# Projections in four 64 by 64 tile positions, half-height transposes, and a share of the scaling on GpSimd

### What is the reference?

```
a  = LN(transpose(z1))    # z1: group norm of x plus the first layer's output; [256, 256, 64]
b_ = LN(transpose(z2));   c = LN(transpose(z3))
z12 = lin(a,  l1) * sigmoid(lin(a,  g1))
z13 = lin(a,  l2) * sigmoid(lin(a,  g2))
p2  = lin(b_, l3) * sigmoid(lin(b_, g3))
p3  = lin(c,  l4) * sigmoid(lin(c,  g4))
t1 = einsum('bikc,bkjc->bijc', p2, z12)
t2 = einsum('bikc,bjkc->bjic', p3, z13)
z  = elu(sigmoid(lin(a, g5)) * lin(LN(t1 + t2), l5))
```

### What was edited?

A projection's product with 128 output pixels is cut in two with 64 each, written to partitions 0 to 63 and 64 to 127, so that the four pairs of (row half, pixel half) name four 64x64 positions of the array. The same is done in z12. From the second half of p2 on (z12 excepted), a transpose of 128x128 becomes two of 64 rows, whose outputs stand in banks 0 and 1; a unit then takes both banks, so its transposes wait for the copy of the unit before, and three buffers in place of two receive the copies. ScalarE copies unit u + 2 ahead of the sigmoid of unit u in these sets. In z13 and p3 GpSimd scales every unit whose number is divisible by 5 (past the first 12), and VectorE skips it.

```diff
--- before.py
+++ after.py
@@ -298,7 +298,9 @@
 
         def by_pool(unit):
 
-            return set_of(unit) in (P2, Z12) and unit not in BY_DVE
+            if set_of(unit) in (Z13, P3):
+                return unit - Z13 * UNITS_SET > SCALE_FIRST and unit % 5 == 0
+            return unit not in BY_DVE
 
         def shifts(unit):
 
@@ -350,6 +352,16 @@
 
             kt, i = unit // (UNITS_SET // 2), unit % (UNITS_SET // 2) * 2 * UNIT
             return view(A, kt * C * HALF + i, [[UNIT, 2], [HALF, C], [1, UNIT]])
+
+        def by_halves(unit):
+
+            return unit >= UNITS_SET // 2 and set_of(unit) != Z12
+
+        def turned_ap(unit):
+
+            if unit < UNITS_SET // 2:
+                return aT[unit % 2]
+            return (*aT, Z[:, 3 * NPX:3 * NPX + UNIT * TILE] if set_of(unit) == P2 else g5_out[2])[unit % 3]
 
         def unit_ap(unit, dims):
             return view(S[slot_of[chunk_of(unit)]], unit % CHUNK_UNITS * UNIT * TILE, dims)
@@ -535,10 +547,21 @@
                 def turn(unit):
 
                     scaled(pe, unit)
-                    wait(pe, evac, unit - 1)
                     x = unit_ap(unit, [[1, UNIT * TILE]])
+                    if not by_halves(unit):
+                        wait(pe, evac, unit if unit == UNITS_SET else unit - 1)
+                        for t in range(UNIT):
+                            ins = pe.transpose(bank[unit % 2][:, t * P:(t + 1) * P], x[:, t * TILE:(t + 1) * TILE], ident)
+                        ins.then_inc(turned, 1)
+                        return
+                    wait(pe, evac, unit)
                     for t in range(UNIT):
-                        ins = pe.transpose(bank[unit % 2][:, t * P:(t + 1) * P], x[:, t * TILE:(t + 1) * TILE], ident)
+                        for px in range(2):
+                            half_px = slice(px * C, (px + 1) * C)
+                            o = bank[px][:, t * C:(t + 1) * C]
+                            if set_of(unit) == Z13:
+                                o = view(bank[px], t * COLS, [[P, 2], [1, COLS]])
+                            ins = pe.transpose(o, x[half_px, t * TILE:(t + 1) * TILE], ident[half_px, half_px])
                     ins.then_inc(turned, 1)
 
                 def project(unit):
@@ -549,11 +572,11 @@
 
                     wait(pe, lin_r if unit < UNITS_SET // 2 else gated, free)
                     for t in range(UNIT):
-                        for h in range(2):
-                            half_rows = slice(h * C, (h + 1) * C)
-                            x = aT[unit % 2][half_rows, t * P:(t + 1) * P]
+                        for h, px in ((0, 0), (1, 1), (0, 1), (1, 0)):
+                            half_rows, half_px = slice(h * C, (h + 1) * C), slice(px * C, (px + 1) * C)
+                            x = turned_ap(unit)[half_rows, t * P + px * C:t * P + (px + 1) * C]
                             w = view(W_OF[s][half_rows, :], h * C, [[TILE, 2], [1, C]])
-                            o = ps[:, at + h * BANK + t * P:at + h * BANK + (t + 1) * P]
+                            o = ps[half_px, at + h * BANK + t * P:at + h * BANK + (t + 1) * P]
                             ins = pe.matmul(o, x, w, start=True, stop=True)
                     ins.then_inc(proj, 1)
 
@@ -564,11 +587,11 @@
                     pe.wait_ge(evac, UNITS_SET + 8 * (wb + 1))
                     pe.wait_ge(gated, free)
                     for t in range(2):
-                        for h in range(2):
-                            half_rows, parts = slice(h * C, (h + 1) * C), 3 - h
-                            x = zT[wb % 2][half_rows, (m + t) * P:(m + t + 1) * P]
+                        for h, px in ((0, 0), (1, 1), (0, 1), (1, 0)):
+                            half_rows, half_px, parts = slice(h * C, (h + 1) * C), slice(px * C, (px + 1) * C), 3 - h
+                            x = zT[wb % 2][half_rows, (m + t) * P + px * C:(m + t) * P + (px + 1) * C]
                             w = view(W_OF[Z12][half_rows, :], h * C, [[TILE, parts], [1, C]])
-                            o = ps[:, at + h * BANK + t * Z12_TILE:][:, 0:parts * C]
+                            o = ps[half_px, at + h * BANK + t * Z12_TILE:][:, 0:parts * C]
                             ins = pe.matmul(o, x, w, start=True, stop=True)
                     ins.then_inc(proj, 1)
 
@@ -698,16 +721,22 @@
 
                         dst = view(zT[wb % 2], e * UNIT * M, [[P, COLS], [M, UNIT], [1, M]])
                         src = view(bank[unit % 2], 0, [[1, COLS], [P, UNIT], [COLS, M]])
+                    elif not by_halves(unit):
+                        dst, src = turned_ap(unit), bank[unit % 2]
+                        if unit >= 2:
+                            act.wait_ge(proj, unit - 1)
                     else:
-                        dst, src = aT[unit % 2], bank[unit % 2]
+                        dst = view(turned_ap(unit), 0, [[P, UNIT], [C, 2], [1, C]])
+                        src = view(ps, 0, [[C, UNIT], [BANK, 2], [1, C]])
                         if s == Z13:
 
-                            dst = view(dst, 0, [[COLS, UNIT], [P, M], [1, COLS]])
-                            src = view(src, 0, [[P, UNIT], [COLS, M], [1, COLS]])
-                        if unit % UNITS_SET >= 2 or s == P3:
-                            act.wait_ge(proj, slots_of(unit - 2) + 1)
-                        elif s == Z13:
-                            act.wait_ge(g5_st[unit % 2], 16 * g5_stores(unit % 2))
+                            dst, src = turned_ap(unit), view(ps, 0, [[BANK, 2], [1, 2 * P]])
+                        if s == Z13 and unit % UNITS_SET < 3:
+                            act.wait_ge(g5_st[unit % 3], 16 * g5_stores(unit % 3))
+                        else:
+                            act.wait_ge(proj, max(slots_of(unit - 3) + 1, UNITS_SET // 2))
+                        if unit == UNITS_SET // 2:
+                            act.wait_ge(st_Z, 32 * len(X_Z))
                     act.activation(dst, src, ACT.Copy).then_inc(evac, 1)
 
                 def sigmoid(g):
@@ -798,11 +827,11 @@
                         copy_turned(half + m - MIXSLOTS + 2)
 
                 for u in range(half, UNITS_SET):
+                    copy_turned(u + 2)
                     if u == half + 2:
                         act.wait_ge(gn_var, 2)
                         act.activation(t_a, t_b, ACT.Sqrt).then_inc(gn_root, 1)
                     sigmoid(u)
-                    copy_turned(u + 2)
                 for e in range(2, 8):
                     copy_turned(UNITS_SET + e)
                 for wb in range(WB // 2):
@@ -821,9 +850,9 @@
                     act.wait_ge(tri, g + 1)
                     act.activation(group_ap(g), group_sums(g), ACT.Copy).then_inc(z_1, 1)
                 for u in range(Z13 * UNITS_SET, 4 * UNITS_SET):
-                    sigmoid(slots_of(u))
                     if u + 2 < 4 * UNITS_SET:
                         copy_turned(u + 2)
+                    sigmoid(slots_of(u))
 
                 for g in range(NTRI):
                     act.wait_ge(*((z_less, g + 1) if g < LATE_GROUPS else (z_2, g + 1)))
@@ -1099,8 +1128,9 @@
                     dve.tensor_tensor(z, z, view(rstd_dve, k * STEP_J, [[1, STEP_J], [0, C]]), ALU.mult).then_inc(u_sc, 1)
 
                 for u in range(2 * UNITS_SET):
-                    if SCALE_FIRST <= u + SCALE_LEAD < 2 * UNITS_SET:
-                        scale(Z13 * UNITS_SET + u + SCALE_LEAD)
+                    ahead = Z13 * UNITS_SET + u + SCALE_LEAD
+                    if SCALE_FIRST <= u + SCALE_LEAD < 2 * UNITS_SET and not by_pool(ahead):
+                        scale(ahead)
                     gate(Z13 * UNITS_SET + u)
```

### What does the profiler show before the change?

One profiled execution on the slowest core, in us unless ns is written; L12 is line 12 of the kernel. 1 busy time (PEld: TensorE's weight loads), 2 busy tenths in 40 slices (PEclk: granted clock), 3 DMA queues, 4 the chain that ended last, 5 costly groups with the idle time before them and its releaser, 6 DMA issues.

```text
span 491.3 us, 9664 instructions; the slowest of 8 cores (479.0 to 491.3 us)
## 1 busy us (share of the span) xinstructions
PE 410.8 (84%) x3472; PEld 320.2 (65%) x3472; DVE 369.0 (75%) x942; ACT 276.3 (56%) x574; POOL 272.8 (56%) x246
## 2 busy tenths in 40 slices
PE   0687754897999699898989899999999998992893
PEld 0266644332333588677768899888888887992892
DVE  2888887786999864797866620599999984799795
ACT  1055562274667666776657533666666664233694
POOL 0699592150516549949997000468777740760397
PEclk9997796698999789999989899999999998997898
DMA  8969993099999627289994100444444405507835
GB/s 226 329 239 295 342 337 131 0 262 324 289 310 295 231 64 281 96 267 316 338 322 165 44 0 1 161 133 149 163 173 173 158 17 105 155 0 179 250 141 202
DMA packets 48598, 94.12 MB, mean 192 GB/s; under 512 B 18724, under 2 KB 35494, under 8 KB 40872
## 3 DMA queue, kind: packets, MB, share of 16 engines
q1 hardware_dynamic: 27304, 72.54, 45.5%
q10 hardware_dynamic: 21248, 20.97, 13.4%
HBM read 68.34 MB, written 25.17 MB: 190 GB/s over the span
## 4 chain that ended last, share of the span: by engine, by line
PE 51%; DMA 13%; DVE 12%; POOL 12%; ACT 5%; issue 4%; SPq 1%; ACTq 1%; POOLq 0%; DVEq 0%
PE ps L557 18%; PE ps L541 12%; PE ps L582 8%; DVE arena L873 6%; PE ps L572 6%; DMA arena<-z 4%; DMA arena<-x 4%; PE ps L627 3%; POOL arena L492 3%; POOL arena L471 3%; POOL arena L468 3%; POOL arena L520 2%; DMA arena<-x_cols 2%; DMA arena<-matrices 2%; DMA x_rows<-arena 1%
## 5 line engine op out<-in xcount | busy, mean ns | idle before, releaser
L468 POOL TENSOR_TENSOR arena<-arena 128x512 f32<-128x512 f32 x126 | 145.1, 1167 | 163.4 <-DVE arena L891 83.0
L557 PE MATMUL ps<-arena 64*128 64x128 f32 x1536 | 116.9, 295 | 1.1 <-ACT arena L711 1.1
L557 PEld LDWEIGHTS ps<-arena 64*128 64x128 f32 x1536 | 98.2, 196 | 17.9 <-issue 16.1
L541 PE MATMUL ps<-arena 128*128 128x128 f32 x512 | 87.7, 298 | 19.4 <-ACT arena L711 13.2
L936 DVE TENSOR_TENSOR arena<-ps,arena 128x512 f32<-128x512 f32 x80 | 55.0, 688 | 50.5 <-ACT arena L719 49.8
L719 ACT ACTIVATE arena<-ps 128x512 f32<-128x512 f32 x96 | 57.4, 598 | 63.0 <-PE ps L557 50.6
L541 PEld LDWEIGHTS ps<-arena 128*128 128x128 f32 x512 | 57.7, 148 | 40.3 <-issue 22.1
L711 ACT ACTIVATE arena<-ps 128x512 f32<-128x512 f32 x128 | 75.8, 595 | 6.9 <-PE ps L541 6.5
L471 POOL TENSOR_TENSOR arena<-arena 128x512 f32<-128x512 f32 x62 | 66.7, 1076 | 4.9
L627 PE MATMUL ps<-arena 128*128 128x512 f32 x128 | 63.4, 640 | 6.7 <-ACT arena L783 6.4
L873 DVE BATCH_NORM_STATS2 arena<-arena 128x6 f32<-128x128 f32 x256 | 54.0, 279 | 14.9 <-DMA arena<-z 14.8
(11 more groups left out here) (116 smaller groups left out, 399.5 us busy)
## 6 DMA issues: line engine op xcount, KB each, us to landing
arena<-z SPq DMA_DIRECT2D x24, 1024.0 KB, 7.5
arena<-x SPq DMA_DIRECT2D x16, 1024.0 KB, 20.5
x_cols<-arena ACTq DMA_DIRECT2D x16, 512.0 KB, 4.5
x_rows<-arena ACTq DMA_DIRECT2D x16, 512.0 KB, 6.5
arena<-x_cols SPq DMA_DIRECT2D x8, 1024.0 KB, 8.2
arena<-x_rows SPq DMA_DIRECT2D x8, 1024.0 KB, 5.1
sg_d<-arena ACTq DMA_DIRECT2D x16, 256.0 KB, 7.8
arena<-x_cols SPq DMA_DIRECT2D x16, 256.0 KB, 6.0
```

Of the source, the lines that this page charges most:

```text
L468: pool.tensor_tensor(x, x, factor_ap(unit, shift_p, shift_3, shift_x), ALU.add).then_inc(shifted, 1)
L541: ins = pe.transpose(bank[unit % 2][:, t * P:(t + 1) * P], x[:, t * TILE:(t + 1) * TILE], ident)
L557: ins = pe.matmul(o, x, w, start=True, stop=True)
```

### What were the times without the change?

| | |
|---|---|
| median of 3 runs | 494.64 us (491.68 to 496.69) |
| profiled execution, its own time | 493.08 us |
| span of the profiled (slowest) core | 491.3 us (cores 479.0 to 491.3) |
| busy, share of the span | PE 84%, VectorE (DVE) 75%, ScalarE (ACT) 56%, GpSimd (POOL) 56% |
| chain that ended last, by engine | PE 51%, DMA 13%, DVE 12%, POOL 12%, ACT 5% |
| z13 and p3 in the trace | about 306 to 413 us, 64 units |

### Faster or slower?

New time over old: 1.0119, so slower.

The changed kernel takes 499.61 us (median of 4 runs, 497.37 to 502.02); the kernel before took 493.97 us beside it. The ratio is 1.0119, with a 95% interval of 1.0068 to 1.0169: slower by 1.2 per cent. Ratios leave out slow executions (a die ran longer at a lower granted clock, or the time lay over 1.5 per cent above the fastest), while a median in us is of all executions of its kernel. The slowest core of the profiled execution has a span of 495.6 us.

The account below looks back on a forecast made before the run. TensorE was taken to pace z13, p3 and p2's second half, then GpSimd with loads to bind z13 and p3. Gains of 7 and 2 us gave 494.6 - 9 = 485.5 us, 8 times in 10 between 473 and 510.

Parts of the forecast that it names:

- z12, where nothing was to change: In z12 GpSimd is busy 24.1 of 25 us and DMA 0.99, so no gain comes there.
- A unit of TensorE's work falls from 1.68 to 1.45 us: In z13 and p3: transposes fall from 0.58 to 0.45 us a unit, projections from 1.09 to 1.0.
- The gap between the records of one position that was to go: In projections: each position streams the same columns, four positions serve twice the records, and the gap between one position's records can go.
- The 68 ns a record that the prediction read: Projections before the change: 16 records in 1.09 us a unit, 68 ns apart, alternating between two row halves.
- Z13 and p3 take 1.57 us a unit because GpSimd and loads bind, a gain of 7 us: GpSimd's shifts 1.29 plus scalings 0.22 make 1.51; waiting for loads, 1.57, 0.11 less a unit over 64 units.
- VectorE, with four fifths of the scaling, takes 0.69 + 0.75 = 1.44 us a unit and does not bind: In z13 and p3: VectorE has 0.69 us for the gate and 0.8 x 0.94 for scaling, 1.44 a unit.
- The second half of p2 gives 2 us more: The second half of p2 is paced by TensorE too and gains 2 us more.
- The single-buffered transposes cost little, as ScalarE has time to spare: Where transposes take both banks: little cost, as ScalarE has 0.6 us a unit to spare.
- The way to the other side: Issue or weight-load time holds projection records at 45 ns: 2.0 us a unit, 80 units, 520 us; slower by over 1%: 0.27.

### Why was the prediction wrong?

The prediction said 485.5 us, faster by 9 us: 7 from z13 and p3, 2 from the second half of p2. Measured were 499.6 us against 494.0, slower. Z13 and p3 gained 4.4 us, the second half of p2 lost 7.4 and z12, where nothing was to change, 1.2.

**The main cause.** The four positions double the records of a projection, and beside the faster half-height transposes TensorE then stands still between its instructions. By all that the trace shows it asks for them faster than they arrive. With the projections put back to two positions of 64 by 128, and the rest of the change kept, the kernel took 485.2 us in place of 499.6, a ratio of 0.9836 to the kernel before in place of 1.0119. TensorE's idle time that no wait explains went from 11.2 us to 0.5. With the four positions alone in the kernel before, this idle time was 2.9 us, and the kernel's time did not change measurably (ratio 0.9976, 0.9916 to 1.0036).

That this idle time is the fetching of instructions rests on the trace: TensorE stops between products that wait for nothing, and all 73 gaps over 0.3 us end 1.27 to 1.69 us behind a packet of the instruction queue, though such packets come only every 6 us or so. The five such gaps of the two-position kernel end 1.21 to 1.51 us behind one, without four positions. It also rests on the rate. In z13 and p3 the idle time was 0.0 us at 24 records per us, 0.3 at 33, 0.0 at 39, 0.6 at 44 and 5.4 at 56. Two runs meant to bring the gaps back with more instructions in two positions slowed TensorE itself (65 ns for each idle wait; 2.03 us a unit with products cut in two), so no experiment has separated the fetching from the positions at equal rate. That stays open. The Trainium skill, "Runtime: NRT & Kernel Launch", section "Instruction fetch mechanics", says that an engine refills its instruction memory in 16 KiB blocks of 256 instructions through a queue of its own, the cost mostly hidden; the trace agrees on the block, with packets of 16,384 bytes and 16 more of them for 4096 more instructions, and on "hidden" for the kernel before, while the changed kernel stood still for 11.2 us.

Not all of the 14.4 us between the two kernels need be these gaps. With two positions the transposes and the projections also have one tile shape, and a unit's work on TensorE took as little as 1.25 us in place of 1.43. The kernel before changes shape twice a unit as well, so this does not explain why the changed kernel was slower than it; it is a gain that neither of them had.

**The second cause.** The second half of p2 opens with group means, variances, a root and reciprocals that every later step needs. From the input of the first mean to the root it took 10.1 us on one core before and 15.4 after. The change put this chain behind other work: unit 16's projection and the first group mean behind transposes that wait for a copy, and the root behind a copy and a table load of 1.28 us. With only the order of these few instructions altered the kernel took 491.6 us (ratio 0.996), and the stretch from the mix to z12 48.2 us in place of 52.4. With two positions as well it took 42.8 us, less than the 45.0 of the kernel before, and the whole kernel 483.7 us, ratio 0.9759.

**Point by point.**

- *A unit of TensorE's work falls from 1.68 to 1.45 us.* Measured 1.43: right in size. The projections went from 1.09 to 1.03 us, the transposes from 0.58 to 0.39. The gap between the records of one position that was to go was hardly there: each of two positions took a record every 112 ns on average, each of four one every 109. The 68 ns a record that the prediction read are 59 on average within a projection and a step of 202 ns to the transposes behind it.
- *Z13 and p3 take 1.57 us a unit because GpSimd and loads bind, a gain of 7 us.* 101.5 / 64 = 1.59, a gain of 4.4 us: the size nearly right, by luck, as the reason was wrong. TensorE's own 64 x 1.43 = 91.5 us and 5.4 us of idle time that no wait explains made 97 of it; the rest are 2 us of short waits, 2.1 us at half clock and what is not located. With two positions the stage took 96.3 us, 1.50 a unit, and there VectorE and GpSimd do bind.
- *VectorE, with four fifths of the scaling, takes 0.69 + 0.75 = 1.44 us a unit and does not bind.* It did not, but it would not have done with all of it either: the sum counts a scaling for every unit, and 11 of the 64 are done before z13 begins. With all scaling on VectorE z13 and p3 took 100.1 us, no longer than with GpSimd's share.
- *The second half of p2 gives 2 us more.* This is the step that failed, by 9.4 of the 14.6 us between forecast and measurement: it was taken as 16 more units at TensorE's pace, while its serial opening was not looked at. It lost 7.4 us: 4.2 come back with the order, 5.5 with two positions, both together 9.6. TensorE also ran at half clock (granted clock 0.5) for 23.0 us of it, 9.0 before; there the 32 records of a projection take 1.92 us and not 1.03.
- *The single-buffered transposes cost little, as ScalarE has time to spare.* True in the steady state, wrong where ScalarE has other work in its order: 3.11 us of idle on one transpose, on the chain.
- *The way to the other side: issue or weight loads hold a record at 45 ns, 520 us.* The records did come at 1.03 / 32 = 32 ns. The cost of twice the instructions was real but came in gaps of up to 3 us, not in the spacing, and only where TensorE was fast.

That two positions are the faster shape beside half-height transposes was not foreseen at all. With 64 by 128 tiles for both transposes and projections a unit takes as little as 1.25 us. The Trainium skill, "TensorEngine Tiling (Array Packing)", section "Key Properties", says that changing the tiling mode drains TensorE; the steps between transposes and projections agree with that. They are 153 and 200 ns in the kernel that alternates 64 by 128 and 64 by 64, and 58 and 108 ns in the run with as many records a unit and one shape.

### What carries over to other kernels?

A cut into more, smaller tiles pays with instructions: count records per microsecond before and after, and look at the packets of the instruction queue beside idle time that nothing explains. Here the half-height transposes in the tile shape of the projections shortened a unit from 1.68 to 1.25 us, and four positions took part of that away and brought the gaps. When a double buffer becomes a single one, or two instructions of an engine change places, walk through the serial chains that pass through them (means, roots, table loads), not only the steady loop.

### What did the hardware show that was not expected?

- TensorE's gaps beside the instruction queue last up to 3.0 us each. In z13 and p3, where other queues move data as well (DMA share 0.46 in z13), they made 0.6 us at 44 records per us and 5.4 at 56, and 0.0 at 39.
- A wait on a semaphore already reached costs TensorE about 65 ns when it stands between products (266 us over 4096 of them, on the whole kernel).
- From the last record of one tile shape to the first of another 153 to 203 ns passed in z13 and p3 of these kernels (medians).
- At the full clock a tile position took a projection's record every 112 ns on average with 64 by 128 weights and 128 moving columns, every 112 ns with the same weights and 64 moving columns, and every 109 ns with 64 by 64 weights and 128 moving columns. Halving the columns of either side did not shorten it. Transposes with 64 by 128 weights and 64 moving columns came every 61 to 63 ns, so the shape alone does not set it either; what does is open.
- A projection's weight load took 188 ns with 64 by 128 weights and 133 with 64 by 64, the triangle product's 192 ns with 128 by 128 (medians). The Trainium skill, "TensorE: Matmul & The Clock Gate", section "LDWEIGHTS (loading the stationary operand)", says that a load's time goes by its columns and not its rows; 188 ns for 64 rows and 192 for 128 agree on the rows, and 133 for half the columns is shorter, though not by half.
- Eight transposes of 64 rows pass in 0.27 us beside projections of the same tile shape, and in 0.39 us beside 64 by 64 ones; four of 128 rows took 0.58 us.
